# Four attention layers on eight cores: fewer split operands, unsplit products at full width, and a new plan of loads and fills

## The chip, the cores and the metric

The kernel runs on the 8 cores of one Trainium2 chip, one batch element on each, with no exchange between them. The metric is the device time of the slowest core in microseconds (us). Names of engines: PE is the matrix engine (TensorE), DVE VectorE, ACT ScalarE, POOL GpSimd, SP the engine that issues most transfers here.

## The reference

`x` is 112 x 512 per core, the context `ctx` 375 x 512. Four layers follow one another, all in fp32:

```
for i in 0, 1:                       # grouped: 32 heads of 16 columns, 8 key/value heads
    q = x @ Wq + bq;  k = ctx @ Wk + bk;  v = ctx @ Wv + bv
    o = softmax(q k^T / 4 + mask) v
    x = layernorm(o @ Wo + bo + x) * gamma + beta
# gated: 16 heads of 32 columns, context normalised first
a = layernorm(ctx) * g + b
o = softmax(masked((x @ Wq^T)(a @ Wk^T)^T / sqrt(32))) (a @ Wv^T)
x = x + tanh(gate) * (o @ Wo^T)
# wide: two attentions of 16 heads of 128 columns, each with one appended key and value
for i in 1, 2:
    h = layernorm(x)
    x = x + attention(h @ wq + bq, ctx @ wk + bk, ctx @ wv + bv) @ wo + bo
x = x + gelu(layernorm(x) @ w_fc1 + b1) @ w_fc2 + b2      # 512 -> 2048 -> 512
```

## The kernel before, in words

Precision. Most products are made in the one-pass format fp32r. An operand is split into a high part (ACT: `w_h<-stage`, L619) and the rest (DVE L1255 or POOL L516: `w_l<-stage,w_h`), and `product` (L863 and below) adds three products low x high, high x low, high x high. Some products are native fp32: scores of the wide heads (L1019), weighing by probabilities there (L1071), the wide outward product (L1081), and all transposes.

Weights come as 41 units of 512 x 512 (1 MB): SP loads a unit into one of two `stage` buffers when the unit two before it has been split, and the two parts go into a ring of three, later five, pairs.

Stages. `plan()` writes the steps: the opening `p`; `g0`, 32 heads of the first grouped layer; `b1`, its end (inverse sums, outward product, normalisation, turned rows, new queries); `g1` and `b2` likewise; `m`, 16 gated heads; `b3`; `w0`, 16 wide heads; `b4`; `w1`; `f`, the feed-forward. In a head's step PE turns the probabilities of that head (3 transposes, L1030), scores the head three further on, and weighs a group of four heads done before. DVE takes the maximum (L1307, L1310), ACT the exponential (L674, L678), and the turned probabilities are copied out (and split up to the gated layer: ACT L690, DVE L1330).

Products that depend on the context alone (keys and values of the gated and wide layers) are cut into parts of two products ("fills") and laid between the steps, so that PE has work while a chain of the other engines runs. A table `amount` says how many parts each step takes; each engine then runs its own list in that order, and waits in it in order.

Queries are made as rows (112 x 512, weights moving), copied by ACT, turned by PE with four transposes and copied again; so is the hidden layer of the feed-forward. For grouped and gated heads the three partial products of a score are folded into one by stacking the parts by a selection matrix `pick` (a load). Keys of the gated layer are restacked by 12 transfers within the core (L496), which SP issues after it has loaded unit 11 and the gated keys are there.

In the opening, weights and context are split as they land; all loads are on SP's queue. DVE computes `delta` (from `wide_v`) ahead of the first maximum.

Of the kernel before, what the change touches and what calls it, by code (L numbers as in the profile page):

```python
# [49 lines left out]

def plan():
# [15 lines left out]
    fills = keys(0, 0)[:3] + [("a", c) for c in range(DC)] + keys(0, 0)[3:] + keys(0, 1) + [("mk", t) for t in range(4)]  # L70

    def queries(i, g, others):


        return [("q", i, g)] + ([("t", i, g), others[0]] if g == 0 else [others[0], ("t", i, g)]) + others[1:]

    fills += [("mv", t) for t in range(3)] + keys(0, 2) + values(0, 0)
    for i in range(2):
        v1 = values(i, 1)
        fills += queries(i, 0, v1[0:2]) + queries(i, 1, v1[2:])  # L80
        before = values(0, 2) if i == 0 else keys(1, 2) + values(1, 2)
# [12 lines left out]
    amount |= dict(zip([("b2", k) for k in range(4)], (6, 12, 6, 18)))
    amount |= {("m", s): 2 for s in range(1, 10)} | {("m", 0): 5, ("m", 10): 1}
    amount |= dict(zip([("b3", k) for k in range(5)], (4, 10, 4, 16, 6)))
    amount |= {("w0", s): 9 if s < 10 else 8 for s in range(15)} | {("w0", 15): 2}
    amount |= dict(zip([("b4", k) for k in range(4)], (14, 4, 16, 6)))
    amount |= {("w1", s): 11 if s < 8 else 10 for s in range(10)}
    assert sum(amount.values()) == len(parts), (sum(amount.values()), len(parts))  # L100
    fill_at, ended, begun, done = {}, {}, {}, 0
    for step in steps:
        fill_at[step] = parts[done:done + amount.get(step, 0)]
        done += len(fill_at[step])
        for n, part in fill_at[step]:
            begun.setdefault(n, at[step])
            ended[n] = at[step]
# [15 lines left out]
    units = [(-1, at["p", 3], ("wkv",))]  # L123
    for i in range(2):
        b = f"b{i + 1}"
        units.append((at["p", 1] if i == 0 else at["b1", 3], at["p", 1] if i == 0 else at["b1", 3], ("wq", i)))
        units.append((at[b, 1], at[b, 1], ("wo", i)))
    units += [(at["b2", 3], at["b2", 3], ("mq",)), (at["b3", 1], at["b3", 1], ("mo",))]
    for n, f in enumerate(fills):
        name = {"K": lambda: ("K", f[1], f[2] // 4), "V": lambda: ("V", f[1], f[2]), "q": lambda: f, "mk": lambda: ("mk",),  # L130
                "mv": lambda: ("mv",), "a": lambda: None,
                "t": lambda: None}[f[0]]()
        if name:
# [9 lines left out]
    free = [(-2, 0), (-2, 1), (-2, 2), (at["b3", 0], 3), (at["b3", 0], 4)]  # L143
    slot, prev, split, late = {}, {}, {step: [] for step in steps}, {step: [] for step in steps}
    cap = {"p": 0, "g0": 1, "g1": 1, "m": 1, "b3": 4, "b4": 4, "w0": 4, "w1": 4}
    cap |= {("m", s): 0 for s in range(8, 16)} | {("b3", 2): 0, ("b4", 1): 0}
    cap |= {("g0", s): 0 for s in range(8)} | {("f", 0): 2, ("w0", 14): 0}
    cap |= {("b1", 3): 0, ("b2", 1): 2, ("b2", 3): 0} | {("w1", s): 1 for s in range(10, 16)}
    held = {}
    at_step = -1  # L150
    for first, last, name in units:
# [5 lines left out]
        for c in range(DC):  # L157

            at_step = max(at_step, since + 1 if since >= at["w1", 10] and steps[since][0] == "w1" else since)
            if since == -2:  # L160
                continue
            while len(split[steps[at_step]] + late[steps[at_step]]) >= cap.get(steps[at_step], cap.get(steps[at_step][0], 8)):
                at_step += 1

# [1470 lines left out]
```

## Time and profile before

| | us |
|---|---|
| median of 3 runs (469.15 to 471.2) | 469.51 |
| profiled execution, its own time | 470.91 |
| its span on the slowest core (7); others 461.4 to 468.9 | 469.1 |
| busy: PE / DVE / ACT / POOL | 416.3 / 280.0 / 246.5 / 164.8 |
| granted clock of PE, mean of the cores | 0.961 to 0.974 |
| moved by transfers | 60.65 MB |
| chain that ended last: PE / DVE / DMA / ACT | 62% / 11% / 10% / 7% |

Read it so: the span is from the first to the last instruction of one core; what lies between it and the time of the execution is launch and end. A stage's row gives what each engine was busy in it. PE's busy time is modelled and runs on past a product's end, so small gaps do not show; start-to-start distances are the better price. An fp32 product shows as two records.

### The profile page before, as it was taken

What the parts mean: (1) busy time and instruction counts of PE and PEld (TensorE: products, weight loads), DVE (VectorE), ACT (ScalarE), POOL (GpSimd) and SP (SyncE); (2) the same over time, 40 slices, a digit from 0 to 9 for tenths busy, and PEclk for the clock granted to TensorE, in tenths of its full rate; (3) what the DMA queues carried; (4) which work ended last, traced back from release to release, by engine and by line L of the source; (5) the groups of instructions that cost most, each with busy time, mean ns of one, the idle gap of its engine ahead of it and who ended that gap; (6) DMA issues with size and microseconds to landing.
All of it is one profiled execution on the core that took longest, in us unless ns stands there. A gap on an engine that the chain in (4) does not pass through costs nothing.

```text
span 469.1 us, 6814 instructions; the slowest of 8 cores (461.4 to 469.1 us)
## 1 busy us (share of the span) xinstructions
PE 416.3 (89%) x2244; PEld 335.1 (71%) x2244; DVE 280.0 (60%) x630; ACT 246.5 (53%) x610; POOL 164.8 (35%) x174
## 2 busy tenths in 40 slices
PE   2784999997999965998999999999999999997696
PEld 1574888775887845986777787877868888764475
DVE  5455989547894834987385663542477527453471
ACT  3544999548894523965464443433155434352182
POOL 5003281289200401706355552313346416130130
PEclk9987999998899997999999999999999999999799
DMA  8892031054200095462255656134225763324020
GB/s 178 247 235 88 1 136 46 3 181 147 90 2 2 3 242 170 147 235 90 90 180 182 236 217 214 52 147 179 91 89 180 252 168 147 123 92 179 0 89 21
DMA packets 10567, 60.65 MB, mean 129 GB/s; under 512 B 1522, under 2 KB 2559, under 8 KB 4516
## 3 DMA queue, kind: packets, MB, share of 16 engines
q1 hardware_dynamic: 10004, 57.44, 37.7%
q10 hardware_dynamic: 528, 2.77, 2.1%
q8 instruction: 19, 0.31, 0.3%
q14 instruction: 16, 0.13, 0.1%
HBM read 57.65 MB, written 0.25 MB: 123 GB/s over the span
## 4 chain that ended last, share of the span: by engine, by line
PE 62%; DVE 11%; DMA 10%; ACT 7%; issue 4%; SPq 4%; POOL 2%; ACTq 0%; DVEq 0%
PE bank L926 16%; PE bank L869 13%; PE bank L923 11%; PE bank L1030 6%; PE bank L1081 5%; PE bank L1071 4%; DMA wide_v_b<-wide_v 4%; PE bank L1019 3%; DMA k_raw<-pick 3%; ACT probs L674 2%; SPq L496 2%; DMA wo_raw<-wo 2%; DVE probs L1307 2%; ACT w_h L619 2%; PE bank L997 2%
## 5 line engine op out<-in xcount | busy, mean ns | idle before, releaser
L516 POOL TENSOR_TENSOR w_l<-stage,w_h 128x512 fp32r<-128x512 f32 x86 | 117.4, 1373 | 203.1 <-ACT w_h L619 201.0
L619 ACT ACTIVATE w_h<-stage 128x512 fp32r<-128x512 f32 x139 | 78.2, 623 | 17.5 <-DMA stage<-w 8.8
L1255 DVE TENSOR_TENSOR w_l<-stage,w_h 128x512 fp32r<-128x512 f32 x78 | 64.0, 861 | 25.4 <-ACT w_h L619 25.2
L1030 PE MATMUL bank<-ident,probs 112*125 112x112 f32 (+1 forms) x336 | 57.5, 281 | 9.0 <-DVE probs L1318 3.8
L1030 PEld LDWEIGHTS bank<-ident,probs 112*125 112x125 f32 (+1 forms) x336 | 48.8, 181 | 23.0 <-ACT probs L674 9.9
L674 ACT ACTIVATE probs<-probs,neg_max 112x375 f32<-112x375 f32 x80 | 48.4, 605 | 16.4 <-DVE neg_max L1307 16.3
L1307 DVE CUSTOM_DVE_ANT_0 probs<-bank,mask_b 112x375 f32<-112x375 f32 x80 | 43.3, 544 | 15.9 <-PE bank L1008 8.1
L678 ACT ACTIVATE probs<-bank,neg_max 112x376 f32<-112x376 f32 x32 | 18.4, 575 | 45.8 <-DVE neg_max L1310 45.8
L1310 DVE TENSOR_REDUCE neg_max<-bank 112x1 f32<-112x376 f32 x32 | 17.3, 544 | 30.8 <-PE bank L1019 30.8
L1081 PE MATMUL bank<-wo_raw,o 128*112 128x512 f32 x64 | 32.6, 595 | 3.1 <-DMA wo_raw<-wo 2.7
L1330 DVE TENSOR_TENSOR pt_l<-bank,pt_h 125x336 fp32r<-125x336 f32 x64 | 32.2, 503 | 3.4 <-ACT pt_h L690 3.2
L997 PE MATMUL bank<-k_s,q_s 128*112 128x376 f32 x64 | 26.9, 425 | 6.9 <-DVE neg_max L1307 6.4
L923 PE MATMUL bank<-ctx_h,w_l 128*128 128x376 f32 x128 | 31.6, 358 | 0.3 <-DVE k_raw L1392 0.3
L690 ACT ACTIVATE pt_h<-bank 125x336 fp32r<-125x336 f32 x64 | 28.8, 450 | 5.9 <-PE bank L1030 4.9
L923 PE MATMUL bank<-ctx_l,w_h 128*128 128x376 f32 x128 | 31.6, 356 | 0.0
L742 ACT ACTIVATE v_raw<-bank 126x512 f32<-126x512 f32 x24 | 14.3, 598 | 32.8 <-PE bank L926 32.8
L923 PE MATMUL bank<-ctx_h,w_h 128*128 128x376 f32 x128 | 30.6, 350 | 0.0
L926 PE MATMUL bank<-w_h,ctx_l 128*126 128x512 f32 x96 | 29.5, 422 | 0.0
L926 PE MATMUL bank<-w_l,ctx_h 128*126 128x512 f32 x96 | 27.5, 405 | 0.0
L926 PE MATMUL bank<-w_h,ctx_h 128*126 128x512 f32 x96 | 27.2, 401 | 0.0
L1071 PEld LDWEIGHTS bank<-pt,v_raw 126*128 126x128 f32 x192 | 25.8, 191 | 1.7 <-issue 0.5
L1326 DVE COPY pt<-bank 126x336 f32<-126x336 f32 x32 | 16.1, 504 | 18.0 <-PE bank L1030 17.7
(207 smaller groups left out, 867.6 us busy)
## 6 DMA issues: line engine op xcount, KB each, us to landing
stage<-w SPq DMA_DIRECT2D x39, 1024.0 KB, 5.8
wo_raw<-wo SPq DMA_DIRECT2D x8, 1024.0 KB, 8.5
rows_b<-rows ACTq DMA_DIRECT2D x4, 672.0 KB, 6.1
stage<-w SPq DMA_DIRECT2D x4, 512.0 KB, 10.4
k_s<-km_h SPq DMA_DIRECT2D x8, 188.0 KB, 7.8
k_s<-km_l SPq DMA_DIRECT2D x4, 188.0 KB, 7.8
ctx_raw<-ctxT SPq DMA_DIRECT2D x2, 375.0 KB, 7.7
k_raw<-nat SPq DMA_DIRECT2D x1, 750.0 KB
```

Source lines behind the costliest of these rows:

```text
L516: pool.tensor_tensor(unit_parts(name)[1][:, c], raw, unit_parts(name)[0][:, c], ALU.subtract).then_inc(w_lo_pool, 1)
L619: act.activation(unit_parts(name)[0][:, c], stage[UNIT[name] % 2][:, c], ACT.Copy).then_inc(w_hi_scalar, 1)
L674: act.activation(p[:, 0:S], p[:, 0:S], ACT.Exp, bias=neg_max[:, G:G + 1], scale=-1.0, accum_out=row_sum[:, G:G + 1]).then_inc(exp_done, 1)
L869: last = pe.matmul(to, l, r, start=start and k == 0, stop=stop and k == len(terms) - 1)
L923: last = pe.matmul(b[:, 0:KEYS], wt[:, c, t * P:(t + 1) * P], cx[:, c, 0:KEYS], **flags)
L926: last = pe.matmul(b[0:n_rows, :], cx[:, c, t * n_rows:(t + 1) * n_rows], wt[:, c, :], **flags)
L997: pe.matmul(SB[G % 2][0:L, 0:KEYS], q_s[:, kv // 2, kv % 2, g * L:(g + 1) * L], k_s[:, kv // 2, :], start=True, stop=True).then_inc(s_read ...
L1030: last = pe.transpose(T[G % 2][0:n, c * L:(c + 1) * L], probs[:, G % 4, c * n:(c + 1) * n], ident[0:L, 0:L])
L1071: last = pe.matmul(weighed_bank(N)[:, 0:L], v_raw[:, t, head * P:(head + 1) * P], place(G)[:, t], start=t == 0, stop=t == 2)
L1081: pe.matmul(R[0:L, :], o3[:, N % 4], wo_raw[N // 4 % 2][:, h % 4, :], start=h == 0, stop=h == 15).then_inc(out3_done, 1)
L1255: vec.tensor_tensor(unit_parts(name)[1][:, c], stage[UNIT[name] % 2][:, c], unit_parts(name)[0][:, c], ALU.subtract).then_inc(w_lo_vector, 1)
L1307: vec.tensor_tensor_reduce(probs[:, G % 4, 0:S], SB[G % 2][0:L, 0:S], m[:], scale, FLT_MAX, ALU.add, ALU.min, neg_max[:, G:G + 1]).then_in ...
```

## The change

- Opening: nothing is split. The first queries, keys and values are native fp32 products on raw weights; the raw first weights are loaded in pieces; 12 products on the identity run on PE ahead of them. The `pick` matrix is made by POOL and not loaded. The splits of the context, the grouped values, the second layer's keys, `delta` and other work of the opening now stand among the heads of `g0`.
- Weights as the stationary operand: `across` makes queries (all layers) and the hidden layer of the feed-forward in turned form at once, 16 products of 112 columns in place of 12 of 512, 4 transposes and a copy.
- Native fp32 at full width for: weighing in the grouped and gated layers, the gated keys and values, the outward products of the first three layers. Their weights are no longer split: 20 units are, 29 are `raw`, in three, later four, buffers. Probabilities up to the gated layer are copied once, by DVE or ACT.
- `ROOM` and `COST` replace the table `amount`; fills stand elsewhere. Restacking is issued at the start of `b2`.

```diff
+PARTS = {"K": 6, "V": 6, "q": 8, "mk": 4, "mv": 4, "a": 1}
+COST = {"K": 38, "V": 49, "q": 38, "mk": 63, "mv": 86, "a": 25}
+ROOM = {("g0", s): 40 for s in range(9, 32)}
+ROOM |= {("g1", s): 40 for s in range(32)} | {("g1", 0): 80}
...
-    amount = {("g0", s): 1 for s in range(1, 22)} | {("g0", 0): 3, ("g1", 0): 2}
...
+    soonest = {("q", 0, 0): at["b3", 3], ("q", 1, 0): at["b4", 2], ("mv", 0): at["b2", 0]}
...
-        sp.wait_ge(fill_low, DC + 4)
+        def restack():
+            sp.wait_ge(o_ready, 2 * KVH)
+            sp.wait_ge(km_lo, 4)
...
+        sp.dma_start(xt[:].rearrange("p c l -> p (c l)"), xT_in).then_inc(xT_landed, 16)
+        load_pieces(("wq", 0), 0, 2, wq_landed[0])
+        load_pieces(("wq", 0), 2, 4, wq_landed[1])
+        load_pieces(("wkv",), 0, 1, k0_landed)
...
+        load_split(UNITS[0])
+        sp.dma_start(nat, nat_in).then_inc(nat_landed, 16)
...
+        load_split(UNITS[1])
+        sp.dma_start(X[:], x_in).then_inc(x_landed, 16)
+        sp.dma_start(rows[:].rearrange("l r d -> l (r d)"), rows_in[0].broadcast_to([L, 3 * D])).then_inc(rows_landed, 16)
...
+        def across(to, name, j, c):
+            return pe.matmul(to[:, j * L:(j + 1) * L], raw[SLOT[name]][:, j, c * P:(c + 1) * P], xt[:, c], start=c == 0, stop=c == DC - 1)
...
-            last = product(O[:, 0:4 * L], [((v_h[:, c, win], v_l[:, c, win]), (pt_h[:, Q % 2, c, :], pt_l[:, Q % 2, c, :]))],
-                           start=kv == 0 and c == 0, stop=kv == KVH - 1 and c == 2)
+            last = pe.matmul(O[:, 0:4 * L], v_g[:, c, win], pt_g[:, Q % 2, c, :], start=kv == 0 and c == 0, stop=kv == KVH - 1 and c == 2)
...
-        def output(name, parts, lo, count, done):
+        def output(name, o, signal, count, done):
+            pe.wait_ge(signal, count)
+            pe.wait_ge(*raw_arrived(name))
+            for j in range(4):
+                last = pe.matmul(SB[0][0:L, :], o[:, j * L:(j + 1) * L], raw[SLOT[name]][:, j, :], start=j == 0, stop=j == 3)
...
+        for _ in range(12):
+            pe.matmul(T[0][:, 0:P], ident[:], ident[:], start=True, stop=True)
```

How it stands in a row on the engines. First ACT about heads 3 to 6 of the first layer, before: exponentials (`probs,row_sum`), copies of turned probabilities (`pt_h`), queries (`q_s`).

```order
L674 ACTIVATE probs,row_sum<-probs,neg_max 112x375
L690 ACTIVATE pt_h<-bank 125x3x112
L666 ACTIVATE q_s<-bank 64x448
L674 ACTIVATE probs,row_sum<-probs,neg_max 112x375
L690 ACTIVATE pt_h<-bank 125x3x112
L674 ACTIVATE probs,row_sum<-probs,neg_max 112x375
L690 ACTIVATE pt_h<-bank 125x3x112
```

The same place on ACT now, from head 5 on (`w_h<-stage` is the high part of a weight unit, `pt_g` a native copy):

```order
L660 ACTIVATE probs,row_sum<-probs,neg_max 112x375
L654 ACTIVATE q_s<-bank 128x448
L614 ACTIVATE w_h<-stage 128x512
L660 ACTIVATE probs,row_sum<-probs,neg_max 112x375
L736 ACTIVATE ctx_h<-ctx_raw 128x378
L614 ACTIVATE w_h<-stage 128x512
L660 ACTIVATE probs,row_sum<-probs,neg_max 112x375
```

A piece of a weight unit now stands behind each of these exponentials; before, the first of them stood behind head 8's. SP's list of loads before, from the ninth transfer on:

```order
L475 DMA bv_b<-bv 125x256
L476 DMA mask_b<-mask 112x375
L477 DMA gate_b<-gate 112x1
L452 DMA stage<-w 128x2048
L480 DMA k_raw<-nat 125x1536
L481 DMA mask_u<-mask 112x375
L482 DMA X<-x 112x512
L483 DMA rows_b<-rows 112x1536
L484 DMA wide_v_b<-wide_v 16x512
L452 DMA stage<-w 128x2048 x4
```

And SP now, at the same place (`stage<-w` is a unit that is split, `raw<-raw` one that is not):

```order
L480 DMA bv_b<-bv 125x256
L457 DMA raw<-raw 128x512
L445 DMA stage<-w 128x2048
L483 DMA k_raw<-nat 125x1536
L484 DMA y<-wide_v 16x512
L485 DMA gate_b<-gate 112x1
L445 DMA stage<-w 128x2048
L487 DMA X<-x 112x512
L488 DMA rows_b<-rows 112x1536
L489 DMA mask_u<-mask 112x375
L453 DMA raw<-raw 128x2048 x2
L445 DMA stage<-w 128x2048 x3
```

The second and third unit to be split now stand behind `nat`, as `X` and `rows_b` did and do. Last PE at the end of the gated layer, now: the gated weighing (`ptm,vm`), the last fill of keys (L890), the outward product (`raw,o_m`), the turned rows (`ident,y`), the wide queries (`xt,raw`) and values (L893).

```order
L1034 MATMUL bank<-ptm,vm 32x112 x6
L890 MATMUL bank<-ctx_h,w_h 128x376 x4
L1071 MATMUL bank<-raw,o_m 112x512 x4
L1087 MATMUL bank<-ident,y 128x112 x4
L841 MATMUL bank<-xt,raw 128x112 x16
L893 MATMUL bank<-w_l,ctx_h 126x512 x4
```

Before, PE went from the outward product's last piece to the turned rows so:

```order
L869 MATMUL bank<-w_h,om_h 112x512
L926 MATMUL bank<-w_h,ctx_h 126x512 x4
L926 MATMUL bank<-w_l,ctx_h 126x512 x4
L926 MATMUL bank<-w_h,ctx_l 126x512 x4
L926 MATMUL bank<-w_h,ctx_h 126x512 x4
L926 MATMUL bank<-w_l,ctx_h 126x512 x4
L1111 MATMUL bank<-ident,y 128x112 x4
```

The twenty value products that stood between have moved behind the wide queries.

## Rows read from the trace of the kernel before

**Rows 1.** Busy time by stage, core 7: stage, busy of each engine, granted clock, DMA share, GB/s.

```profile
0.00:40.70 40.70, 20.81 (x98) 16.23 (x98) 19.63 (x32) 16.58 (x36) 11.35 (x29) 0.92 0.84 210
40.70:84.50 43.80, 40.55 (x242) 35.89 (x243) 38.27 (x114) 40.08 (x114) 15.59 (x13) 0.95 0.15 55
84.50:145.70 61.20, 55.54 (x309) 46.28 (x309) 43.48 (x123) 45.87 (x126) 26.29 (x39) 0.94 0.23 81
145.70:179.90 34.20, 26.60 (x135) 21.21 (x133) 16.31 (x27) 11.41 (x23) 6.93 (x5) 0.97 0.46 114
179.90:209.20 29.30, 26.95 (x239) 25.04 (x239) 25.02 (x83) 22.31 (x60) 10.28 (x8) 0.92 0.53 186
209.20:235.40 26.20, 24.28 (x120) 18.32 (x121) 14.87 (x25) 13.19 (x27) 11.06 (x9) 1.00 0.24 81
235.40:327.70 92.30, 92.30 (x474) 72.83 (x474) 49.86 (x93) 40.85 (x94) 38.94 (x35) 1.00 0.50 179
327.70:347.30 19.60, 18.64 (x92) 14.99 (x91) 10.52 (x22) 6.51 (x15) 7.63 (x7) 1.00 0.17 54
347.30:434.10 86.80, 83.34 (x428) 64.16 (x426) 46.70 (x87) 34.78 (x82) 30.17 (x25) 1.00 0.49 166
434.10:469.00 34.90, 27.27 (x117) 20.16 (x116) 15.40 (x27) 14.92 (x35) 6.59 (x5) 0.89 0.11 37
```

**Rows 2.** Opening: chain of waits (start, us, what), and ACT's timeline at the context.

```profile
5.74 13.43 DMA k_raw<-pick
21.68 17.69 DMA wide_v_b<-wide_v
...
11.88 0.52 ACT L765 ACTIVATE ctx_h<-ctx_raw 128x378 fp32r<-128x378 f32 x1 [1.23 <-DMA ctx_raw<-ctxT]
```

**Rows 3.** Opening: timeline rows, issues (KB, us to landing), and one stretch as in rows 1.

```profile
22.84 2.19 ACT L619 ACTIVATE w_h<-stage 128x512 fp32r<-128x512 f32 x4 [1.53 <-DMA stage<-w]
20.32 0.39 SPq L481 DMA_DIRECT2D mask_u<-mask  x1
...
mask_u<-mask SPq DMA_DIRECT2D x1, 41.0 KB, 15.3
...
34.00:40.00 6.00, 0.93 (x6) 0.61 (x4) 1.54 (x3) 0.00 (x0) 4.05 (x17) 0.82 0.61 170
```

**Rows 4.** Prices on PE: runs of products in the chain of waits, then two timeline rows.

```profile
84.47 1.85 PE bank L869 x9
152.65 4.12 PE bank L923 x24
209.20 1.15 PE bank L869 x18
221.94 6.49 PE bank L926 x28
241.43 0.66 PE bank L1071 x6
247.78 0.86 PE bank L1081 x2
...
126.28 0.48 PE L1030 MATMUL bank<-ident,probs 112*125 112x112 f32 x3
126.53 0.40 PE L997 MATMUL bank<-k_s,q_s 128*112 128x376 f32 x1
```

**Rows 5.** Restacking: the first issue on SP, and PE's first gated score with its wait.

```profile
162.41 0.61 SPq L496 DMA_DIRECT2D k_s<-km_h  x1
...
179.86 0.97 PE L1008 MATMUL bank<-k_s,q_s 96*112 96x376 f32 x2 [7.30 <-DMA k_s<-km_h]
```

**Rows 6.** End of the gated layer, chain of waits: sum with x, and the turned rows.

```profile
215.37 0.76 DVE X L1522
...
221.22 0.72 PE bank L1111 x4
```

**Rows 7.** A stretch of the feed-forward, as in rows 1.

```profile
436.00:444.00 8.00, 5.68 (x15) 4.09 (x16) 2.32 (x6) 0.71 (x2) 2.25 (x2) 0.58 0.00 0
```

More of the change, by code:

```diff
@@ L96, in plan @@
[L96 to L107, printed above, removed]
+    fills += values(0, 0)[:1] + [("mv", t) for t in range(3)] + values(0, 0)[1:] + keys(0, 2)
@@ new lines, in plan @@
+    fill_at, ended, begun = {step: [] for step in steps}, {}, {}
+    parts = [(n, part) for n, f in enumerate(fills) for part in range(PARTS[f[0]])]
+    spent = 0
+    for k, step in enumerate(steps):
+        spent = min(spent, 0) - ROOM.get(step, 0)
+        while parts:
+            n, part = parts[0]
+            cost = COST[fills[n][0]]
+            if spent + cost // 2 > 0 or soonest.get(fills[n], 0) > k:
+                break
+            spent += cost
+            fill_at[step].append(parts.pop(0))
+            begun.setdefault(n, k)
+            ended[n] = k
+        if not ROOM.get(step, 0):
+            spent = 0
@@ new lines, in plan @@
+    assert not parts, (len(parts), fills[parts[0][0]])
+    for i, first in (0, at["w0", 0]), (1, at["w1", 0]):
+        for h in range(HEADS3):
+            assert ended[fills.index(("K", i, h))] < first + h - 2 or h < 3, (i, h, steps[ended[fills.index(("K", i, h))]])
+        for g in range(4):
+            assert ended[fills.index(("V", i, g, 2))] <= first + 4 * g, (i, g, steps[ended[fills.index(("V", i, g, 2))]])
+            assert ended[fills.index(("q", i, g))] < max(first + 4 * g - 2, first)
@@ L120, in plan @@
             evac[steps[k]].append(n)
[L123 to L128, printed above, removed]
+    units, raw = [], []
     for n, f in enumerate(fills):
[L130 to L133, printed above, removed]
+        if f[0] in "KV":
+            name = (f[0], f[1], f[2] // 4 if f[0] == "K" else f[2])
@@ L157, in plan @@
         for c in range(DC):
[L159 to L162, printed above, removed]
+            at_step = max(at_step, since)
+            while len(split[steps[at_step]] + late[steps[at_step]]) >= cap.get(steps[at_step], cap[steps[at_step][0]]):
                 at_step += 1
@@ L189 @@
-WO_BEFORE = outward_loads()
-FIRST_UNITS = [name for name in UNITS if PREV[name] is None and SLOT[name] < 3]
+        split_step.append(at_step)
+    loads = [(-1 if k < 2 else split_step[k - 2], first, "split", name) for k, (first, last, name) in enumerate(units)]
+    free, held = [(-1, 0), (-1, 1), (-1, 2), (at["b3", 1], 3)], {}
+    for first, last, name in raw:
+        free.sort()
+        since, s = free.pop(0)
+        slot[name], prev[name] = s, held.get(s)
+        held[s] = name
+        free.append((last, s))
+        assert since < first, (name, steps[since])
+        loads.append((since, first, "raw", name))
@@ L193, in low_engines @@
+    loads = [u for u in loads if u[3] not in (("wq", 0), ("wkv",))] + [(at["b2", 0], at["b2", 0], "restack", None)]
+    loads.sort(key=lambda u: (u[0], u[1]))
+    return steps, fills, fill_at, early, evac, [u[2] for u in units], [u[2] for u in raw], slot, prev, split, late, [u[2:] for u in loads]
+STEPS, FILLS, FILL_AT, EARLY_EVAC, EVAC, UNITS, RAW, SLOT, PREV, SPLIT, LATE_SPLIT, LOADS = plan()
+UNIT = {name: k for k, name in enumerate(UNITS)}
 def low_engines():
-    step_of = {piece: step for when in (SPLIT, LATE_SPLIT) for step in STEPS for piece in when[step]}
@@ L494, in _ @@
[L494 to L501 removed]
+        sp.dma_start(mask_u8[:], mask2_in.broadcast_to([L, S])).then_inc(mask2_landed, 16)
@@ L502, in _ @@
+        for kind, name in LOADS:
+            if kind == "split" and UNIT[name] >= 2:
+                load_split(name)
+            elif kind == "raw":
+                load_raw(name)
+            elif kind == "restack":
+                restack()
         sp.wait_ge(x3_done, 3)
```

1032 lines of the change are left out of this document (474 added, 558 removed).

## The prediction

> **What bounds the kernel now.** I read the table by stage first [rows 1]. TensorE (PE) is busy in nearly all of the span, but for different reasons. In the two stages of wide attention (235.4 to 327.7 and 347.3 to 434.1) it has no gap worth naming: there the time is PE's work. In the two grouped stages (40.7 to 84.5, and the second part of 84.5 to 145.7) PE, DVE and ACT are all near full: a head takes about 1.1 us on each, so PE's work and the pair exponential plus copy on ACT share the bound. In the gated stage (179.9 to 209.2) DVE is busy 25.0 of 29.3 us. And three places wait: the opening, the restacking, the end.
>
> The chain of waits then shows the opening [rows 2]: two transfers fill it, the last landing at 39.4; the first maximum of the first layer follows at 40.7, where I cut the stages. DVE stands in its queue behind `delta`, which needs `wide_v`, the last of the small transfers. PE has nothing else to do. The restacking of the gated keys is issued from 162.4 and PE's first gated score starts at 179.9, after 7.3 us of idle [rows 5].
>
> Prices on PE, from start to start in the chain and the timeline [rows 4]. Split operands (fp32r): 6.49/28 = 0.232 us at 512 columns, 4.12/24 = 0.172 at 376, 1.85/9 = 0.205 at 448, 1.15/18 = 0.064 at 112. Native fp32: 0.66 for three of 112 columns = 0.22, 0.86 at 512 (two records are one product). A straight line between gives 0.76 at 448, 0.64 at 376, 0.45 at 256: interpolated, with the two measured ends as bounds. Turning a head is 126.53 − 126.28 = 0.25 us, a transpose 0.08.
>
> **The change, part by part.** *Products on PE.* A native product replaces three split ones, so it is cheaper only where a product is narrow. Values of the grouped layers: 16 × (3×0.76 − 9×0.205) = +6.9. Gated values: 16 × (0.66 − 9×0.064) = +1.3. Gated keys 16×0.64 − 48×0.172 = +2.0, gated values' projection 12×0.86 − 36×0.232 = +2.0, three outward projections 3×(3.44 − 2.78) = +2.0. Queries and feed-forward with the weight stationary: 16×0.22 = 3.5 instead of 12×0.232 + 4×0.08 = 3.1, 14 times behind the opening (8 wide, 2 narrow, 4 of feed-forward) = +5.7. Moved from the opening into the first layer: 12 value products of 256 columns (5.4) and four of the second layer's keys (2.6) = +8.0. Together +28 us of work for the engine that is the bound. The price of the stationary form has bounds 0.19 (0.66/3 less what the switch of operands may cost) and 0.22; I take 0.22, the row's own; the other end is worth 7 us.
>
> Counted by stage with these prices, PE has before / after: first layer 34.1 / 46.0; its end and the second layer 47.2 / 63.8; its end 26.6 / 29.0; gated 21.7 / 21.7; its end 24.0 / 22.6; first wide 90.3 / 86.5; between 19.0 / 17.9; second wide 79.9 / 82.3; feed-forward 24.8 / 26.2: 367.6 / 396. Rows 1 give the same stages 428.3 us, so 61 us of them are waits and low clock. The change must live on these 61 and on the opening's 40.7.
>
> *Opening.* Nothing is split, so a product starts when its bytes are there. By the order on SP 2.39 MB lie up to and with the second half of the context. In the trace 1.83 MB had landed when ACT took the third chunk of the context at 11.9 (0.154 MB per us: 15.5 us for 2.39 MB) and 3.57 MB when the picks landed at 19.2 (0.186: 12.9 us) [rows 2]; I take 14.8, near the earlier row. Then come four products (half their 2.6 us), 0.5 for the high part, 0.6 for the low part, eight picks 1.4, copies 1.0: first maximum near 20 instead of 40.7, −20.7. If PE runs at its lower clock there it is 23.
>
> *First layer: the loads come too late for it.* ACT now does `w_h<-stage` between exponentials from head 2 on, and waits there in order; the 2nd unit is due at head 6, the 3rd at head 10. On SP both stand behind `nat`. In the trace the unit ahead of `nat` had landed at 22.8, and the 41 KB of `mask_u`, issued right behind `nat` at 20.3, landed 15.3 us later, at 35.6: `nat` holds the queue 12.7 us. `wide_v`, the last of the small ones, landed at 39.4 [rows 2], and between 34 and 40 only 170 GB/s moved [rows 3]. After: first unit at 22, `nat` to 34.7, second unit 36.5, X and rows 39, two raw weights 43, third unit (issued when POOL has done the first, near 29) 46. PE alone, with 9.6 and 13.4 us of counted work ahead of them, would be at head 6 at 29.6 and at head 10 at 33.4. So a wait of 7 us, one of 6 to 9, and head 10 at 46. From there 32.6 us of work, 1.5 of ordinary gaps and 1.4 for the clock that an idle stretch costs: the stage ends at 81.5, not at 84.5. Of 20.7 us won, 17.7 are given back.
>
> The Trainium skill ("DMA: Bandwidth & Descriptors", Why a DMA increments its semaphore by 16 and not by 1) says that a transfer uses the largest number of engines up to 16 that divides its partitions: 125 partitions, as `nat` has, would get 5. By that rule everything behind `nat` queues on those five, and the third unit comes at 46 as forecast; with `nat` on all 16 it would cost 3 us and the rest would be the first rival. The 12.7 us of the row agree with the rule.
>
> *Second layer.* ACT loses two copies of three and DVE all subtractions, so neither bounds any longer; PE does, with the gated keys and values among the heads. Work 63.8 and 3.5 of gaps (before 14, 3 of them low clock) = 67.3 instead of 61.2: +6.1.
> *Its end.* Restacking is issued when the last head is weighed, 2.7 us into the stage, and needs 179.9 − 162.4 = 17.4 us: 20, while PE has 29 us of work here. Hidden, by 9 us. 30.0 instead of 34.2: −4.2.
> *Gated layer.* DVE loses one of four operations per head (25.0/16 = 1.6 us for all four); PE's 21.7/16 = 1.36 with a little gap, 1.45, bounds then, and 2 us to start: 25.2 instead of 29.3, and no low clock at its start: −4.1.
> *Its end.* Here cover is lost. Before, 16 value parts lay beside the normalisation; now no fill lies between the outward projection and the turned rows, since the next fill is the wide query that needs these rows. The normalisation takes 221.22 − 215.37 = 5.9 us [rows 6]. Counted: 2.0 + 3.4 + 5.9 + 0.9 + 16.8 = 29.0, and 2.5 for the low clock after such an idle stretch (436 to 444 is granted 0.58 on the mean [rows 7], the lower level of 1.2 GHz for most of it, after the normalisation's idle time there): 31.5 instead of 26.2, +5.3.
> *Wide layers, between, feed-forward.* Same gaps, PE's work by the count: −3.8, −1.1, then +2.4 less 3.2 us of gap for the outward weights that now have four buffers: −0.8, and +1.4. Splits of 21 units vanish from ACT, DVE and POOL: worth nothing there, as PE covers them.
>
> **Sum** against the profiled execution: 469.1 − 20.7 + 17.7 + 6.1 − 4.2 − 4.1 + 5.3 − 3.8 − 1.1 − 0.8 + 1.4 = 464.9 of span. That execution lasted 470.9 in its own time, 1.4 above the median of 469.5; I take the difference of 4.2 from the median: 465.
>
> **Rivals.** *Loads in time (faster).* If the queue behind `nat` drains as fast as the 16 engines can, the third unit lands before 36. Then the first layer is 46.0 + 2.5 instead of 61.5: 452. For it: the bytes themselves, 10.5 MB, need less at the 250 GB/s and more seen elsewhere. Against it: the 15.3 and 17.7 us of the small transfers [rows 2, 3].
>
> *Loads later still (slower).* 10.5 MB at the opening's mean of 210 GB/s [rows 1] are 50 us, and the tail at 170 GB/s adds 4: third unit at 54, then 3 us of low clock instead of 1.4. All of it is on the path, since head 10's exponential stands behind it on ACT: 465 + 8 + 2 = 475. It decides from a landing at about 52; until then the change is not slower.
>
> *The restacking is last again.* POOL, ACT and SP are all in order; if SP reaches it only with other loads in flight and it takes 9 us more than now, gated scores begin late, at no gain there: 465 + 5 = 470. Against: its two conditions, the last weighed head and the keys' low parts, are both there early.
>
> *It does not relieve what it says.* If narrow products cost 0.19 (above), 458; it lies inside the forecast's own range of 457 to 470.
>
> **Numbers.** Forecast 0.36, loads in time 0.29, loads later 0.24, restacking 0.11. A measurement of this kernel cannot tell less than about 0.5% (2.3 us) from no change. Faster by more than that (below 467.2): 0.23 of the forecast and all of the first rival, 0.52. Within: 0.10 + 0.08 = 0.18. Slower: 0.03 + 0.24 + 0.03 = 0.30. The range for 8 in 10 reaches both outer cases: 450 to 477. The likeliest case alone: 457 to 470.
>
> **What would show it.** Opening: first maximum at 18 to 23. ACT `w_h<-stage` with two waits of 6 to 9 us on the load, ending near 36.5 and 46; the rival has none, the other one over 10. Head cadence of the second layer 1.3 to 1.4 us with PE full. No PE wait on `k_s<-km_h`. An idle of 5 to 6 us between the gated outward projection and the turned rows, followed by products at half speed. Sixteen stationary products in 3.5 us. The prediction is wrong if the first layer ends before 75 or after 88, or if the wide stages, where nothing but the count of work speaks, move by more than 3 us from 88.5 and 86.

## The result, and the profile after

The changed kernel takes 499.16 us (median of 4 runs, 498.26 to 501.53), the kernel before 470.2 beside it: 1.0624 times as long, 95% interval 1.0577 to 1.0671. The forecast was 465, with a range to 477. In some executions of any kernel the cores of one die are granted less clock and take some per cent longer: those are left out of every time below, which leaves one of six for e4, and cores 0 to 3 of its profiled one. The profiled execution has a span of 497.9 us on its slowest core (6), 487.5 to 497.9 on all. The page of the profile, its head:

```profile
span 497.9 us, 6662 instructions; the slowest of 8 cores (487.5 to 497.9 us)
...
PE 469.3 (94%) x2352; PEld 351.9 (71%) x2352; DVE 208.9 (42%) x522; ACT 188.4 (38%) x477; POOL 90.6 (18%) x107
```

PE is 53 us busier than before, where I had counted 28 more; DVE and ACT lost a quarter of their work and POOL nearly half, and the time is longer all the same. The table by stage, core 6, cut at the same events as [rows 1] (opening; first layer; its end and the second layer; its end; gated; its end; first wide; between; second wide; feed-forward), columns as in [rows 1]:

```profile
0.00:17.00 17.00, 13.39 (x82) 10.96 (x82) 3.27 (x9) 5.48 (x13) 8.78 (x26) 0.99 0.89 249
17.00:98.30 81.30, 74.77 (x265) 49.36 (x264) 40.72 (x109) 34.54 (x95) 19.08 (x22) 0.81 0.40 117
98.30:177.80 79.50, 77.15 (x336) 50.02 (x335) 39.59 (x114) 36.97 (x101) 12.20 (x17) 1.00 0.21 75
177.80:205.70 27.90, 27.90 (x117) 17.25 (x117) 8.65 (x17) 3.61 (x7) 0.98 (x1) 1.00 0.71 197
205.70:238.50 32.80, 30.38 (x184) 23.61 (x183) 20.68 (x68) 19.59 (x54) 5.08 (x4) 0.90 0.16 54
238.50:269.00 30.50, 26.21 (x134) 21.15 (x135) 12.42 (x24) 9.30 (x19) 10.62 (x9) 0.89 0.40 153
269.00:357.50 88.50, 87.46 (x481) 70.86 (x480) 35.80 (x76) 35.37 (x82) 14.65 (x12) 1.00 0.44 158
357.50:376.50 19.00, 18.64 (x107) 15.72 (x105) 8.97 (x19) 5.36 (x12) 6.29 (x7) 1.00 0.58 210
376.50:461.30 84.80, 84.53 (x480) 68.22 (x479) 31.92 (x73) 29.84 (x72) 10.69 (x8) 1.00 0.32 111
461.30:497.90 36.60, 28.91 (x183) 24.74 (x181) 6.85 (x13) 8.30 (x22) 2.25 (x2) 0.95 0.10 36
```

Beside the forecast, and beside experiments e1 and e5 (below), each on its slowest core, in us. A stage "opening" ends with the first maximum, the first layer with its last weighing:

| stage | forecast | changed kernel (core 6) | e1 (core 1) | e5 (core 3) |
|---|---|---|---|---|
| opening | 20 | 17.0 | 22.6 | 23.3 |
| first layer | 61.5 | 81.3 | 65.7 | 56.8 |
| its end, second layer | 67.3 | 79.5 | 70.3 | 70.0 |
| its end | 30.0 | 27.9 | 27.9 | 27.9 |
| gated | 25.2 | 32.8 | 31.3 | 32.5 |
| its end | 31.5 | 30.5 | 30.2 | 30.0 |
| first wide / between / second wide / feed-forward | 88.5 / 18.5 / 86 / 36.3 | 88.5 / 19.0 / 84.8 / 36.6 | 88.0 / 19.0 / 86.0 / 36.9 | 88.0 / 19.0 / 86.0 / 36.5 |

The cores differ in the opening: in the changed kernel the first maximum is at 17.1 to 17.9 us on four of them and at 22.2 to 24.2 on the others, where PE waits for the context. So a first layer is best compared over all cores. From first maximum to last weighing it takes 66.9 to 81.1 us in the changed kernel (mean 72.7), 61.3 to 69.1 in e1 (64.9) and 55.3 to 57.0 in e5 (56.2), each in one execution.

Seven stages of ten are within 3 us. The miss of 33 lies in three: +19.8, +12.2 and +7.6, less 6.5 in the others. In the second layer neither a wait nor the clock explains it: the granted clock is 1.00 and PE is busy in 77.15 of 79.50 us. So the price of PE's work there is wrong. PE's timeline of a head and its neighbours in that layer (start, us, line, forms):

```profile
133.10 0.42 PE L975 MATMUL bank<-k_s,q_s 64*112 64x376 f32 x1
133.45 1.02 PE L1021 MATMUL bank<-pt_g,v_g 125*128 125x448 f32 x2
134.31 0.80 PE L867 MATMUL bank<-a_f,raw 128*128 128x376 f32 x2
134.94 0.48 PE L1008 MATMUL bank<-ident,probs 112*125 112x112 f32 x3
135.35 0.42 PE L975 MATMUL bank<-k_s,q_s 64*112 64x376 f32 x1
```

A head takes 135.35 − 133.10 = 2.25 us. Turn to score is 0.41, score to the next 0.35, weighing to the next 0.86. In [rows 4] turn to score is 0.25 and the score is `128*112`; here it is `64*112`. The change had also made the grouped scores products on 64 rows of `q_s` and `k_s`, those of the own half, where before a score ran over 128 rows with zeros in the other half. The score itself takes as long as before (0.42 against 0.40); what has grown is the distance to its neighbours on both sides. Four heads use rows 0 to 63 and the next four rows 64 to 127, and the distances are the same in both, so it does not matter which half.

### The profile page after: what moved, and what is told of

It is laid out like the page before. It is cut to its first block, busy times and chain, and to the rows that moved or that the text cites. A ratio compares the mean times of both kernels' runs of the same rounds, so it can differ in the third digit from the quotient of the medians.

```text
span 497.9 us, 6662 instructions; the slowest of 8 cores (487.5 to 497.9 us)
## 1 busy us (share of the span) xinstructions
PE 469.3 (94%) x2352; PEld 351.9 (71%) x2352; DVE 208.9 (42%) x522; ACT 188.4 (38%) x477; POOL 90.6 (18%) x107
## 4 chain that ended last, share of the span: by engine, by line
PE 86%; DMA 4%; DVE 3%; issue 2%; POOL 2%; ACT 2%; ACTq 0%; SPq 0%; DVEq 0%; POOLq 0%
PE bank L893 14%; PE bank L890 12%; PE bank L841 12%; PE bank L1021 8%; PE bank L1008 7%; PE bank L1057 5%; PE bank L975 4%; PE bank L997 4%; PE bank L1047 4%; DMA stage<-w 3%; PE bank L1034 2%; PE bank L867 2%; PE bank L832 2%; PE bank L869 2%; PE bank L918 2%
## 5 line engine op out<-in xcount | busy, mean ns | idle before, releaser
L508 POOL TENSOR_TENSOR w_l<-stage,w_h 128x512 fp32r<-128x512 f32 x50 | 64.9, 1312 | 287.0 <-ACT w_h L614 286.8
L841 PEld LDWEIGHTS bank<-xt,raw 128*128 128x128 f32 x480 | 61.1, 206 | 3.6 <-issue 1.1
L841 PE MATMUL bank<-xt,raw 128*128 128x112 f32 x480 | 61.9, 289 | 1.2 <-DVE xt L1322 0.6
L614 ACT ACTIVATE w_h<-stage 128x512 fp32r<-128x512 f32 x80 | 46.1, 620 | 20.4 <-PE bank L890 9.8
L1021 PE MATMUL bank<-pt_g,v_g 125*128 125x448 f32 x96 | 49.5, 609 | 0.5 <-POOL v_g L533 0.5
L890 PE MATMUL bank<-ctx_h,w_l 128*128 128x376 f32 x128 | 35.7, 390 | 0.4 <-DVE k_raw L1357 0.4
L890 PE MATMUL bank<-ctx_h,w_h 128*128 128x376 f32 x128 | 34.0, 376 | 0.0
L890 PE MATMUL bank<-ctx_l,w_h 128*128 128x376 f32 x128 | 33.8, 372 | 0.0
L1057 PE MATMUL bank<-raw,o 128*112 128x512 f32 x64 | 32.4, 593 | 0.0
L893 PE MATMUL bank<-w_l,ctx_h 128*126 128x512 f32 x96 | 30.6, 428 | 0.0
L893 PE MATMUL bank<-w_h,ctx_l 128*126 128x512 f32 x96 | 30.5, 428 | 0.0
L975 PE MATMUL bank<-k_s,q_s 64*112 64x376 f32 x64 | 28.8, 456 | 1.2 <-DVE k_s L1250 1.2
L893 PE MATMUL bank<-w_h,ctx_h 128*126 128x512 f32 x96 | 29.6, 417 | 0.0
L890 PEld LDWEIGHTS bank<-ctx_h,w_l 128*128 128x128 f32 x128 | 22.9, 196 | 7.2 <-issue 4.7
L1047 PE MATMUL bank<-pt,v_raw 126*128 126x112 f32 x192 | 26.4, 273 | 1.0 <-ACT o L693 1.0
```

The lines of the kernel that those rows point to most:

```text
L508: pool.tensor_tensor(unit_parts(name)[1][:, c], stage[UNIT[name] % 2][:, c], unit_parts(name)[0][:, c], ALU.subtract).then_inc(w_lo_pool, 1)
L614: act.activation(unit_parts(name)[0][:, c], stage[UNIT[name] % 2][:, c], ACT.Copy).then_inc(w_hi, 1)
L841: return pe.matmul(to[:, j * L:(j + 1) * L], raw[SLOT[name]][:, j, c * P:(c + 1) * P], xt[:, c], start=c == 0, stop=c == DC - 1)
L890: done = pe.matmul(b[:, 0:KEYS], wt[:, c, t * P:(t + 1) * P], cx[:, c, 0:KEYS], **flags)
L893: done = pe.matmul(b[0:WT, :], cx[:, c, t * WT:(t + 1) * WT], wt[:, c, :], **flags)
L975: pe.matmul(SB[G % 2][0:L, 0:KEYS], q_s[half, kv // 2, g * L:(g + 1) * L], k_s[half, kv // 2, :], start=True, stop=True).then_inc(s_ready, 1)
```

## The experiments

Theory 1 is these 64 rows. Its rivals: conversions between native fp32 and the other form cost 0.1 us each (2), the late loads and the low clock behind them (3), the native work itself (4).

**e1, full rows in the changed kernel, and e2, half rows in the kernel before.**

```
- q_s[half, kv // 2, g * L:(g + 1) * L], k_s[half, kv // 2, :]      # e1, in score(G)
+ q_s[:, kv // 2, g * L:(g + 1) * L],    k_s[:, kv // 2, :]

- q_s[:, kv // 2, kv % 2, ...],    k_s[:, kv // 2, :]               # e2, before's score(G)
+ q_s[half, kv // 2, kv % 2, ...], k_s[half, kv // 2, :]
```

> The changed kernel with the scores of the two grouped layers contracted over all 128 rows of q_s and k_s instead of the 64 of the own pair of rows. The sum then also holds the product of the neighbouring key head, so the probabilities are others than the reference's; instructions, columns and everything else are the same. Theory 1 (a product on half of the rows costs more beside its neighbours: in the trace of the changed kernel turn to score is 0.41 us and score to next 0.35, before 0.25 and 0.24): 64 heads x 0.27 us = 17 us less, 499 to 482, and turn to score back to 0.25. Theory 3 (the low clock and late loads in the first layer) and theory 4 (the native fp32 work is too much): no change, 499 within 2 us.

> The kernel before with only the rows of the grouped scores changed: 64 rows of q_s and k_s (those that are not zero) instead of 128. Theory 1: 64 x 0.27 = 17 us more work on PE, of which the second layer shows all and the first the part that PE is the bound in: +10 to +17, 470 to 480 to 487. If the rows cost nothing by themselves (theories 3 and 4): 470 within 2.

e1: 479.56 us, 1.017 times the kernel before (1.013 to 1.021), so 19.6 us less than the changed kernel. Theory 1 had 17. It is still slower than the kernel before, and above the range of the forecast: these rows are not the whole miss. Its timeline for the same heads:

```profile
133.40 0.48 PE L1007 MATMUL bank<-ident,probs 112*125 112x112 f32 x3
133.65 0.40 PE L974 MATMUL bank<-k_s,q_s 128*112 128x376 f32 x1
133.89 0.92 PE L1020 MATMUL bank<-pt_g,v_g 125*128 125x448 f32 x2
134.65 0.80 PE L867 MATMUL bank<-a_f,raw 128*128 128x376 f32 x2
135.28 0.48 PE L1007 MATMUL bank<-ident,probs 112*125 112x112 f32 x3
135.53 0.41 PE L974 MATMUL bank<-k_s,q_s 128*112 128x376 f32 x1
```

Turn to score 0.25, score to the next 0.24, weighing to the next 0.76: the head takes 1.88 us, and my count for it (0.25 + 0.24 + 0.76 + 0.64) was 1.89. So theory 2 falls too: native fp32 costs what I had interpolated, and the 0.10 more on the weighing belonged to the 64-row score ahead of it. Where the time goes is seen in the weight loads (PEld). Of the changed kernel:

```profile
133.10 0.17 PEld L975 LDWEIGHTS bank<-k_s,q_s 64*112 64x112 f32 x1
133.45 0.30 PEld L1021 LDWEIGHTS bank<-pt_g,v_g 125*128 125x128 f32 x2 [0.18 <-issue]
```

and of e1:

```profile
133.62 0.18 PEld L974 LDWEIGHTS bank<-k_s,q_s 128*112 128x112 f32 x1
133.72 0.36 PEld L1020 LDWEIGHTS bank<-pt_g,v_g 125*128 125x128 f32 x2
```

With full rows the weights of the weighing are loaded at 133.72, while the score (from 133.65) still runs. With half rows they are loaded at 133.45, together with the product that needs them, 0.35 after the score's start: neither load runs ahead.

e2: 542.6 us, 1.151 times the kernel before (1.148 to 1.155): 72 us more, where theory 1 had at most 17. The price of the rows alone can't be that. The same two layers by stretch, the kernel before (core 0) and then e2 (core 0), columns as above:

```profile
41.00:84.00 43.00, 40.71 (x244) 35.87 (x243) 37.28 (x111) 39.97 (x115) 17.50 (x17) 0.96 0.14 55
85.00:145.00 60.00, 53.94 (x307) 44.91 (x307) 43.50 (x123) 45.84 (x126) 26.25 (x39) 0.97 0.23 83
```

```profile
41.00:120.00 79.00, 79.00 (x227) 61.26 (x226) 38.82 (x105) 39.71 (x109) 16.65 (x16) 0.50 0.08 29
124.00:200.00 76.00, 72.48 (x253) 53.20 (x254) 38.36 (x109) 40.24 (x109) 26.23 (x39) 0.67 0.18 65
```

PE is busy in all of the 79 us (by a modelled busy time, which hides small gaps) and is granted 0.50 of its clock, the lower level of 1.2 GHz, throughout. The 64 rows are the one edit between the two kernels. A head of the second layer at this level, score to next score, on core 0 of e2:

```profile
153.99 0.65 PE L998 MATMUL bank<-k_s,q_s 64*112 64x376 f32 x1
156.60 0.65 PE L998 MATMUL bank<-k_s,q_s 64*112 64x376 f32 x1
```

It takes 2.61 us, where the kernel before takes 1.10 at full clock (core 7, 126.53 to 127.63). Half of 2.61 is 1.31, so by this estimate the rows cost some 0.2 us per head, 13 us over 64, within the 10 to 17 of theory 1; most of the rest of the 72 is the clock. So 64-row scores cost twice here: a gap on both sides, and in e2 the clock. In the first layer of the changed kernel the clock is 0.81 by the second row of the first table; its second layer, with the same scores, has 1.00.

The clock falls with and without 64 rows, after short waits of PE; what differs is whether it comes back. In e2 (core 0) PE waits 0.30, 0.35 and 0.77 us for DVE between 146 and 151, then is granted 0.50 up to 200. In the kernel before (core 0) the clock is 0.78 from 42 to 48 and 1.00 from there. What decides between the two levels is not settled by these runs.

**e12, 96 rows.** It asks what it is about 64.

```
- half = slice(kv % 2 * 64, kv % 2 * 64 + 64)
+ half = slice(0, 96)
```

> The changed kernel with every grouped score contracted over rows 0 to 95 of q_s and k_s (the sum then holds half of the neighbouring key head's product, so the probabilities are others than the reference's). It asks what it is about 64 rows. If PE has to drain where it changes between an array split in two halves of 64 rows and a whole one, 96 rows run as whole: as with 128 rows, 478 to 482, turn to score 0.25 and weight loads ahead of their products. If the cost follows the share of rows that is used: between, some 10 us less than 499, 487 to 491. If any product on fewer rows than the array has costs the same: 499.

Measured 479.36, ratio 1.018 (1.015 to 1.021): as e1. In its timeline turn to score is 0.25, score to weighing 0.24, weighing to the next 0.75:

```profile
131.36 0.48 PE L1008 MATMUL bank<-ident,probs 112*125 112x112 f32 x3
131.61 0.40 PE L975 MATMUL bank<-k_s,q_s 96*112 96x376 f32 x1
131.85 0.92 PE L1021 MATMUL bank<-pt_g,v_g 125*128 125x448 f32 x2
132.60 0.80 PE L867 MATMUL bank<-a_f,raw 128*128 128x376 f32 x2
```

So neither the share of rows nor "fewer than all" costs anything; 64 rows do. The Trainium skill, "TensorEngine Tiling (Array Packing)", Available Configurations and Key Properties, lists tilings of the array by 128, 64 and 32 rows, and says that changing the tiling mode (not merely the tile) drains the engine. By that rule each head has two drains, into and out of its score; the timelines of e1, e12 and the changed kernel agree with it. That it is a drain, and not some other exclusion between the two shapes, no row here shows by itself.

**e3 and e10, the loads.** e3 splits `nat` alone; e10 does so and also asks for the third wide unit before the raw weights.

```
- sp.dma_start(nat, nat_in)
+ sp.dma_start(nat[0:112], nat_in[0:112]); sp.dma_start(nat[112:KT], nat_in[112:KT])
+ load_split(UNITS[2])                       # e10: ahead of the loop over LOADS
```

> The changed kernel with the load of the native context (nat, 125 partitions) issued as two, 112 and 13 partitions, so that the large part goes in even shares to 16 engines. Theory 3: the units behind it land some 9 us earlier, ACT's two waits on stage (3.2 and 5.9 us, ending at 38.2 and 50.2) go, PE has no idle stretch before 50 and less low clock behind it: -8 to -14 us, 499 to 485 to 491. Theory 1 and 4 (the first layer is bound by PE's work whatever the loads do): -3 to 0.

> The changed kernel with the loads alone set right (nat in two, third wide unit ahead of the raw weights), the grouped scores left on 64 rows. It closes the square with e1 and e5. If the two causes add: 499 - 7 (what the loads gave from e1 to e5) = 492. If the loads are covered by PE's extra work as long as the scores are slow: 495 to 499.

The waits that the forecast had named are there in the changed kernel, ACT's timeline on core 6:

```profile
38.19 0.63 ACT L614 ACTIVATE w_h<-stage 128x512 fp32r<-128x512 f32 x1 [3.16 <-DMA stage<-w]
...
50.21 0.63 ACT L614 ACTIVATE w_h<-stage 128x512 fp32r<-128x512 f32 x1 [5.86 <-DMA stage<-w]
```

and its chain of waits:

```profile
35.40 14.78 DMA stage<-w
```

On cores 1, 3, 5 and 7 they are 1.4 to 8.6 us; on cores 0, 2 and 4, whose opening ends later, ACT never waits for a unit, and yet their first layers take 66.9 to 72.0 us. In e3 no wait of ACT on a unit is over 1.9 us on any core, and the last one ends at 45.4. So `nat` did hold up the units behind it on these cores, as the rule of the Trainium skill ("DMA: Bandwidth & Descriptors") quoted in the prediction has it. But e3 takes 496.11 us (1.0524, 1.0494 to 1.0553), e10 496.54 (1.0522, 1.0458 to 1.0585): 3 us for the waits by the medians, 5 by the ratios, not 8 to 14. Part of e10's first layer, core 1:

```profile
40.00:60.00 20.00, 20.00 (x46) 12.46 (x46) 9.14 (x25) 6.27 (x18) 8.80 (x8) 0.52 0.43 145
```

The loads are in time, PE has no gap from 40 to 60, and the clock is 0.52. It fell at about 36, after waits of PE of 0.43, 0.60 and 0.52 us for ACT's exponentials and for `v_g`, none of them for a load. So the low clock of the first layer does not need the late loads.

**e4, the weighing in one pass.** `v_g` and `pt_g` are held as fp32r and multiplied once.

```
- v_g = alloc(g, "v_g", [KT, 3, VW]);        pt_g = alloc(g, "pt_g", [KT, 2, 3, 4 * L])
+ v_g = alloc(g, "v_g", [KT, 3, VW], F32R);  pt_g = alloc(g, "pt_g", [KT, 2, 3, 4 * L], F32R)
```

> The changed kernel with v_g and pt_g, the two operands of the weighing in the grouped layers, held as fp32r and multiplied once: the weighing loses precision against the reference, and that part alone. 48 products of 448 columns in one pass of 0.205 us for a native one. Theory 4 (the native products cost what I counted, 0.76 each): 48 x 0.555 = 27 us less, 472, if PE bounds throughout. Theory 2 (each change between native fp32 and the other form costs about 0.10 us more, weigh to the next being 0.86 in the trace): 48 x 0.655 = 31 us and what the score behind it loses, 468 or less. Were PE not the bound in these layers it would be under 15 us.

It takes 481.43 us (one execution), 17.7 less than the changed kernel; on cores 0 to 3 of the profiled one the spans are 468.0 to 476.2, against 489.8 to 495.3 of the changed kernel's: about 19 us less. Per product the price is as expected; weighing to the next 0.31 instead of 0.86:

```profile
128.01 0.47 PE L1021 MATMUL bank<-pt_g,v_g 125*128 125x448 f32 x1
128.32 0.80 PE L867 MATMUL bank<-a_f,raw 128*128 128x376 f32 x2
```

48 × 0.55 = 26; some 7 to 9 of it were not seen in the times, and why stays open. Theory 4 has the right price, but one that the prediction had counted already.

**e5, both causes set right.** Full rows with zeros in the other half (so the result is the reference's), and e10's loads. The larger `q_s` costs a second copy per pair of key heads, and its room is made by letting the parts of keys and queries share memory with `pt_g`.

```
+ q_s = alloc(g, "q_s", [P, 4, 2, 4 * L], F32R)           # cleared once by DVE
+ for b in range(2):                                      # stacked by halves
+     act.activation(q_s[half, pair, b, :], Q_BANK[pair][half, 0:4 * L], ACT.Copy)
+ # nat in two, third unit first, as in e10
```

> The changed kernel with three things set right: grouped scores over all 128 rows, with the queries of the other key heads held as zeros (two copies where there was one), nat in two transfers, and the third wide unit asked for ahead of the raw weights of the second layer and the gated layer. Theory 1 and 3 together (64-row scores cost 17 to 20 us, late loads the rest): the first layer goes from 81 us to the 61 or less of the forecast, 499 to 466 to 471. If the loads cost nothing beyond what the full rows alone gave back (479.6 with the sum over all rows): 478 to 481.

472.72 us, ratio 1.0026 (1.0006 to 1.0045): 26.4 less than the changed kernel, and 7 less than e1, where the same loads had been worth 3 to 5 with 64 rows. The intervals of the two overlap, so the times do not show that the loads are worth more with full rows. Opening and first layer on core 3:

```profile
0.00:23.30 23.30, 15.90 (x82) 11.94 (x83) 6.94 (x11) 5.91 (x14) 8.79 (x26) 0.84 0.90 206
23.30:80.10 56.80, 54.22 (x264) 41.67 (x264) 39.29 (x110) 35.01 (x96) 19.39 (x22) 0.91 0.49 157
```

Together 80.1 us, where the forecast had 81.5, but with another split: its 61.5 counted on late loads, and without them the first rival's 48.5 was to be expected. 55 to 57 were measured. On core 1 of e5, 40 to 60:

```profile
40.00:60.00 20.00, 20.00 (x105) 15.74 (x104) 15.29 (x46) 12.59 (x36) 6.59 (x6) 1.00 0.46 156
```

105 products in place of e10's 46, at the full clock. Here too it had fallen, to 0.53 from 30 to 36, and it came back.

**e6 and e11, the gated layer,** which stays at 32.5. e6: gated scores over 128 rows (`k_s2`, `q_s2` with 128 partitions, a fourth quarter of zeros). e11: its fills in the first three heads.

```
+ ROOM |= {("m", s): (150, 110, 80)[s] if s < 3 else 26 for s in range(16)}     # e11; 40 each in e5
```

> The same as the run before it, and the gated scores too over 128 rows instead of 96 (a fourth quarter of keys is restacked against queries of zero, four DMAs more). Theory 1 (any product on part of the rows costs more beside a full one; score to next is 0.33 in this stage against 0.24): 16 x 0.09 to 0.15 = 1.5 to 2.5 us less. If 96 rows are as good as 128, 0 to +1 for the four DMAs.

> e5 with the gated layer's fills in its first three heads instead of one part per head (0.04 to 0.15 us of room times ten): the same products, earlier. The theory for the gated layer (32 us instead of the 25.2 of the forecast: 1.72 us per head where I counted 1.36, and a start in which PE waits 2.3 us and then gets 0.66 of its clock for 10 us): the start loses its idle time and its low clock, 4 us less, 472.7 to 469. If only the work counts: the same as e5 within 1 us.

e6: 472.5 us, the same as e5. 96 rows had cost nothing, as e12 found later. PE's timeline in e5 gives the price:

```profile
193.39 0.48 PE L1016 MATMUL bank<-ident,probs 112*125 112x112 f32 x3
193.63 0.41 PE L994 MATMUL bank<-k_s,q_s 96*112 96x376 f32 x1
193.97 0.76 PE L1042 MATMUL bank<-ptm,vm 125*32 125x112 f32 x6
194.66 0.61 PE L899 MATMUL bank<-ctx_h,w_h 128*128 128x376 f32 x2
195.11 0.48 PE L1016 MATMUL bank<-ident,probs 112*125 112x112 f32 x3
```

195.11 − 193.39 = 1.72 us per head: 0.24 + 0.34 + 0.69 + 0.45, where the forecast had 1.45. The products beside the narrow one of 32 columns stand 0.1 us further off (0.34 for 0.24 ahead of it, 0.45 for 0.34 on the two of the fill behind it). It is not the 32 columns alone: in the kernel before the split products of the same 32 columns follow the score at 0.23 to 0.24 (core 7, 187.80 to 193.50). What in the native form adds the 0.1 was not tested.

e11: 475.5 us, ratio 1.0078 (1.0049 to 1.0107), half a per cent slower than e5 by the ratios, where I expected 4 us less. e5 (core 3) from 180 to 190, and e11 (core 6) from 178 to 190 and from 210 to 220:

```profile
180.00:190.00 10.00, 8.34 (x35) 6.39 (x36) 6.29 (x21) 6.79 (x19) 5.08 (x4) 0.66 0.21 69
```

```profile
178.00:190.00 12.00, 10.98 (x68) 9.30 (x66) 7.85 (x27) 8.79 (x23) 4.37 (x4) 1.00 0.32 113
...
210.00:220.00 10.00, 6.84 (x25) 3.91 (x23) 2.93 (x6) 0.68 (x2) 2.28 (x3) 0.84 0.42 137
```

The low clock at the start did go, from 0.66 to 1.00, and so it is on all cores. But the fills were then missing at the end of the layer, ahead of the outward product: PE waits there (6.84 of 10.00 busy). The gap had moved.

**e7, e8 and e9, the same ideas in the kernel before.** e7 moves `delta` behind head 9; e8 also splits `nat`; e9 is e7 with the restacking ahead of the load of the twelfth unit.

```
- for k in range(7, 12): load(k)         # then the twelve restacking transfers
+ for k in range(7, 11): load(k)         # restacking, and then load(11), load(12), ...
```

> The kernel before with one thing moved: DVE's delta, which waits for the last small load (wide_v, landed at 39.4 with DVE idle 4.46 us), from ahead of the first maximum to head 9. If that load alone held the opening: 5.8 us less, 471 to 465. If the values behind the same transfers (POOL's bias waits for rows_b until 39.3) hold PE at the first weighing all the same: 0 to 2 us less.

> The same, and nat in two transfers of 112 and 13 partitions. If nat's uneven spread is what makes the small loads late, rows_b lands some 8 us earlier and nothing waits at the first weighing: 463 or less. If it is only the number of bytes, the same as the run before.

> The kernel before with two things moved: delta behind head 9 as before, and the twelve restacking transfers ahead of the load of the twelfth unit (1 MB, issued at 162.04, 0.4 us ahead of them) instead of behind it. Theory: that megabyte is what the restacking shares the queue with, some 4 us at 250 GB/s, so PE's 7.3 us wait for k_s falls to about 3.5: 467.7 to 464. If the twelve small transfers are slow by themselves (17.4 us from the first issue to the first score): 467 to 468.

e7: 467.7 us, ratio 0.9930 (0.9906 to 0.9954), 3.3 us of the 5.8. On core 4 the first maximum is at 37.25; on core 2 at 41.79, since ACT there waits 7.92 us for the second weights, another load late in the same stretch:

```profile
28.78 2.19 ACT L619 ACTIVATE w_h<-stage 128x512 fp32r<-128x512 f32 x4 [7.92 <-DMA stage<-w]
```

e8: 469.1, ratio 0.9955 (0.9930 to 0.9979), not to be told from e7. What `nat` holds up is not waited for in this kernel once `delta` is gone. e9: 463.8 us (463.24 to 465.25), ratio 0.983 (0.980 to 0.986), the best of all here and faster than both kernels; theory 464. Its first gated score, beside [rows 5]:

```profile
172.44 0.60 PE L1009 MATMUL bank<-k_s,q_s 96*112 96x376 f32 x2 [0.98 <-DMA k_s<-km_h]
```

From the first issue (159.75) to it are 12.7 us instead of 17.4, and PE waits 0.98 us instead of 7.30: one megabyte less ahead of the twelve transfers. On all cores it is 12.6 to 12.8 us, against 16.4 to 18.2 in e7, which has the same `delta`.

## Why the prediction was wrong, step by step

- *The step that failed: the scores were taken as unchanged.* The count has them at the old price (turn 0.25, score 0.24), though the new kernel reads `q_s[half]` and `k_s[half]` where the old one read `q_s[:]` and `k_s[:]`. The description of the change ahead of the prediction does not name this edit, so the step failed in the reading of the code. 64 heads at 0.27 and 48 weighings at 0.11 are 22.6 us of work that stands in no term. e1, which changes nothing else, is 19.6 us faster by the medians and 21 by the ratios. In the second layer it accounts for 9.2 of the 12.2 us (changed kernel less e1), the other 3.0 are in e1 and e5 too and were not taken apart. The sign named for this layer was a head every 1.3 to 1.4 us: from the third head to the last it was 1.75 on the mean, and 1.45 in e1 and e5.
- *It is not the whole miss.* With full rows (e1) the time is 479.6, still 14 over the forecast and above its range. On e1's slowest core the spans miss by 13: gated layer 6.1, first layer 4.2, second layer 3.0, opening 2.6, the rest together −2.8. With the loads in time as well (e5) it is 472.7, no faster than the kernel before. So the gain that was forecast is not there even with both set right.
- *Beside it, also missed: the clock.* I gave the first layer 1.4 us for low clock. 48 to 72 on core 6 is granted 0.57, after ACT's second wait, and e10 has 0.52 from 40 to 60 with no wait for a load in that time. First layer 81.3 instead of 61.5; with full rows and the loads in time 56.8.
- *Loads late in the first layer: the mechanism was right on five cores of eight, its weight was not.* On core 6 two waits of 3.2 and 5.9 us, ending at 38.2 and 50.2; forecast were 6 to 9 us each, ending at 36.5 and 46. With the loads in time the changed kernel gains 3 to 5 us. The rival "later still" named a third unit at 54 and 475 us; the unit came at 50 and the time was 499, so it isn't that rival that won. No rival held the 64 rows.
- *Prices of native products: right.* 0.76 at 448 columns (e1: 0.75 to 0.76), 16 stationary products 3.56 us (3.5), three outward products 3.4 each (3.52). In the chain of waits of the changed kernel:

```profile
197.43 3.56 PE bank L841 x32
...
240.65 3.52 PE bank L1071 x8
...
249.16 6.89 PE bank L841 x32
```

- *Opening: the 20 lies between two groups of cores.* It is 17.1 to 17.9 us on cores 1, 3, 5 and 6, and 22.2 to 24.2 on the others, where PE waits for the context (3.39 us on core 2; none on core 6). That the slowest core shows 3 us less than forecast is luck.
- *Second layer's end and restacking: right.* PE has no wait on `k_s<-km_h`; 27.9 for 30.0.
- *Gated layer: the term of 25.2 was mis-sized by 7.6.* A head takes 1.72 where I had 1.45 (counted work 1.36 and a gap): 4.3 us over 16 heads. The other 3.3 are its start, with waits of PE for DVE and the low clock that I said would go (0.66 in e5 from 180 to 190). My own count gave 21.7 also before, where [rows 1] has PE busy 26.95: the discrepancy stood there to be seen. It is so over all stages behind the opening: the count has 367.6, PE's busy time in [rows 1] adds up to 395.5, and I put all 61 us up to 428.3 down to waits and low clock.
- *Gated layer's end: right.* Idle 3.7 us between outward product and turned rows where 5 to 6 were forecast, then 16 products at half speed (the 6.89 above), 30.5 for 31.5.
- *Wide layers, between, feed-forward: right* within 1.2 us each.
- *The rival of the restacking had its sum wrong.* By the count above it, 9 us more than now only use up the 9 us of cover, so 470 does not follow from it. It did not come.

Of the forecast's own marks for being wrong, "if the first layer ends after 88" is the one that came true: it ended at 98.2, and at 88.1 to 95.6 on the other cores.

## What to carry to other kernels

A product's price is not a property of the product: its rows and columns decide how it stands beside its neighbours, so an operand cut to "only the rows that are not zero" can cost more than multiplying the zeros. Read in the diff the shape of every product, also of those that the change does not talk about, and check the count of work against the busy time of the stage before it is used as a forecast. When one cause is found, run the kernel with it set right and compare that with the forecast: here it explained 20 of 34 us.

## What was not expected of the hardware

- One product of 64 rows among products of the whole array costs 0.27 us around it (0.41 and 0.35 for 0.25 and 0.24), and 0.11 more on a native product behind it; 96 rows cost nothing.
- With such scores PE was granted 0.50 of its clock for 79 us while its modelled busy time had no gap (e2), and 0.52 in e10 from 40 to 60; with full rows, 0.96 in the kernel before and 1.00 in e5 in the same work. In the changed kernel's second layer the same scores, beside more native fp32 work, had 1.00. Why is open.
- Moving one 1 MB load behind twelve small transfers within the core, instead of ahead of them, cut the time from their first issue to the product that needs them all from 17.4 to 12.7 us (e9).
